# Expert weights loaded in four quarters, and slot inputs ahead of the logits on TensorE

**Trace summary.** One profiled execution on the slowest core, in us unless ns is written; L12 is line 12 of the kernel. 1 busy time (PEld: TensorE's weight loads), 2 busy tenths in 40 slices (PEclk: granted clock), 3 DMA queues, 4 the chain that ended last, 5 costly groups with the idle time before them and its releaser, 6 DMA issues.

```text
span 992.2 us, 20638 instructions
## 1 busy us (share of the span) xinstructions
PE 871.5 (88%) x6068; PEld 357.8 (36%) x6068; DVE 783.0 (79%) x2366; ACT 683.1 (69%) x1012; POOL 756.3 (76%) x1179
## 2 busy tenths in 40 slices
PE   4569999999999989998999899999999987897974
PEld 2222233343433333432333343333333323364553
DVE  6676788898888878988898789898989853667845
ACT  0248877868686768786777677777777885733563
POOL 3998888898989787988898888989898731335544
PEclk8559999999999999999999999999999998998988
DMA  4354344466666556564656464656567564587992
GB/s 110 80 96 91 81 103 101 96 128 129 120 138 120 121 112 138 117 137 96 143 108 143 92 122 116 136 117 139 117 131 141 118 136 100 147 220 198 298 337 102
DMA packets 328025, 130.81 MB, mean 132 GB/s; under 512 B 280032, under 2 KB 323840, under 8 KB 327936
## 3 DMA queue, kind: packets, MB, share of 16 engines
q1 hardware_dynamic: 317152, 120.23, 55.2%
q10 hardware_dynamic: 10784, 9.58, 3.0%
HBM read 37.49 MB, written 25.17 MB: 63 GB/s over the span
## 4 chain that ended last, share of the span: by engine, by line
POOL 31%; PE 21%; issue 20%; ACT 13%; DVE 9%; DMA 2%; SPq 2%; POOLq 1%; ACTq 0%; DVEq 0%
POOL rn L517 11%; ACT res L679 10%; PE coll_ps L878 5%; PE f L904 4%; PE score L861 3%; POOL rstd L517 3%; PE b L970 2%; PE f L1015 2%; POOL yrstd L517 2%; POOL xrn L517 2%; POOL value_acc L575 2%; DMA xnT<-xn_parts 1%; POOL var_eps L539 1%; POOL v L529 1%; DVE obn L1630 1%
## 5 line engine op out<-in xcount | busy, mean ns | idle before, releaser
L679 ACT ACTIVATE res<-score 128x1024 f32<-128x1024 f32 x512 | 489.4, 1028 | 143.5 <-PE score L861 142.6
L517 POOL TENSOR_TENSOR rn<-sums,minus_half 128x32 f32<-128x32 f32 x64 | 360.8, 5638 | 6.7 <-DVE sums L1297 6.7
L878 PE MATMUL coll_ps<-res,vpad 128*32 128x512 f32 x2048 | 272.9, 606 | 0.0
L861 PE MATMUL score<-stack 64*128 64x512 f16 x1024 | 172.2, 388 | 37.8 <-ACT res L679 34.8
L861 PEld LDWEIGHTS score<-stack 64*128 64x128 f16 x1024 | 42.3, 93 | 218.7 <-ACT res L679 166.2
L904 PE MATMUL f<-wqk_hi,zT 128*128 128x512 f16 x256 | 92.9, 405 | 2.4 <-ACT gate_q L750 1.3
L517 POOL TENSOR_TENSOR xrn<-xss,minus_half 128x1 f32<-128x1 f32 x64 | 38.2, 597 | 57.2 <-DVE xss L1396 57.2
L904 PE MATMUL f<-wv_hi,zT 128*128 128x272 f16 x256 | 59.8, 296 | 17.3 <-DVE v_raw L1277 12.1
L878 PEld LDWEIGHTS coll_ps<-res,vpad 128*32 128x32 f32 x2048 | 43.3, 108 | 78.0 <-issue 66.2
L970 PE MATMUL b<-wo,coll 128*128 128x256 f32 x248 | 70.1, 405 | 0.0
L523 POOL TENSOR_TENSOR yvar<-ymv,ln_eps 128x1 f32<-128x1 f32 x64 | 15.2, 238 | 61.2 <-DVE ymv L1367 60.5
(11 more groups left out here) (196 smaller groups left out, 1755.4 us busy)
## 6 DMA issues: line engine op xcount, KB each, us to landing
xs<-in_L_attn_x_dram SPq DMA_DIRECT2D x64, 128.0 KB, 3.1
xr<-in_L_attn_x_dram SPq DMA_DIRECT2D x64, 128.0 KB, 2.3
x_scratch<-x SPq DMA_DIRECT2D x64, 128.0 KB, 2.0
combine_scratch<-combT SPq DMA_DIRECT2D x16, 512.0 KB, 3.4
out_dram<-res ACTq DMA_DIRECT2D x16, 512.0 KB, 5.1
stack<-x_scratch SPq DMA_DIRECT2D x8, 512.0 KB, 6.2
stack<-combine_scratch SPq DMA_DIRECT2D x8, 512.0 KB, 6.8
res<-x_scratch SPq DMA_DIRECT2D x8, 512.0 KB, 6.1
```

The lines of the kernel that those rows point to most:

```text
L517: return nc.gpsimd.tensor_tensor(dst, src, minus_half[:, 0:n], ALU.pow)
L679: nc.scalar.activation(res[:, u, 2 * t:2 * t + 2, :], score_ps[t][:, :, :], ACT.Tanh, bias=-THRESH * SHARP / 2, scale=SHARP / 2).then_inc( ...
L861: last = nc.tensor.matmul(score_ps[t][:, odd, :], stack[rows, b % 2, 1, pair, k * P:(k + 1) * P], stack[rows, b % 2, 0, pair, :], start=Tr ...
L878: last = nc.tensor.matmul(coll_ps[32 * q:32 * q + 32, :], vpad[:, b % 2, k, pair, HD * odd:HD * odd + 2 * HD], res[:, 2 * (w // 2) + q // ...
```

**Starting point.**

| what | number |
| --- | --- |
| time, median of three runs | 994.72 us |
| the profiled execution: its own time | 994.02 us |
| its span in the profile | 992.2 us |
| TensorE busy | 871.5 us (88%) |
| VectorE / ScalarE / GpSimd busy | 783.0 / 683.1 / 756.3 us |
| TensorE busy from 500 to 780 us | 263.31 of 280 us |
| TensorE busy from 820 to 840 us, and its granted clock | 16.13 of 20 us, 0.81 of full |
| longest total wait of TensorE from 200 to 780 us | for ScalarE's sigmoids, 23.2 us in 45 waits |
| a slot with slot inputs in mid-kernel: logits' last matmul starts on TensorE | 419.18 us, takes 0.27 us |
| the same slot: VectorE starts to scale these logits | 423.29 us |
| loads of the expert weights w1 and w2 | 4 of 512 KB, 6.1 us from issue to landing |

**Task.**

```python
# attention: 16 heads of 16, q and k normalised per head
resonance = sigmoid((q @ k.T - THRESH) * SHARP)
collapse  = (resonance * gate_q[:, None] * gate_k[None, :]) @ v
x = layernorm(x + collapse @ Wo + bo)
# soft mixture of experts: E = 16 experts, S = 16 slots each, hidden width 64
logits   = (unit(xn) * scale) @ unit(mu)               # xn = layernorm(x), per row
dispatch = softmax(logits, over experts)
combine  = softmax(logits, over all experts and slots)
slot_in  = dispatch.T @ xn                             # the slot inputs
h        = gelu(slot_in @ w1[e] + b1[e])
slot_out = h @ w2[e] + b2[e]
x = layernorm(x + combine @ slot_out)
```

**Patch.** Three things move, and nothing is computed otherwise.

1. SyncE: w1 goes in two halves and w2 in two halves, one each at the end of slots 61, 62, 63 and 64 of SyncE's list, behind the transpositions, the stores and the loads of that slot; in slot 64 that is still ahead of the first two batches' loads. The two loads of b1 move to the end of slot 32. w2 gets a semaphore of its own, on which the first output layer waits; the hidden layer waits for w1 and b1.
2. TensorE: within a slot the order "projection of v, logits, gates, slot inputs, first weighted sum" becomes "slot inputs, projection of v, gates, first weighted sum, logits".
3. VectorE: in every fourth slot the gating of values (`gate_values`) comes ahead of the evacuation of the weighted sums (`gate_sums`) of the batch before.

```diff
-                def load_experts():
-                    sp.wait_ge(sc_ready, 8 * TC * (B - 1))
-                    sp.wait_ge(gate_ready, 2 * (B - 1))
-                    for k in range(KC):
-                        sp.dma_start(w1s[:, k, :, :], w1.rearrange("e (k p) h -> k p e h", p=P)[k]).then_inc(expert_loaded, 16)
+                def load_experts(part):
+                    if part == 0:
+                        sp.wait_ge(sc_ready, 8 * TC * (B - 1))
+                        sp.wait_ge(gate_ready, 2 * (B - 1))
+                    if part < KC:
+                        sp.dma_start(w1s[:, part, :, :], w1.rearrange("e (k p) h -> k p e h", p=P)[part]).then_inc(expert_loaded, 16)
+                    if part == 0:
+                        sp.wait_ge(qn_ready, NCH)
+                        for i in range(2):
+                            sp.dma_start(qk[16 * i:16 * i + 16, 0, 0:D], b2).then_inc(b2_loaded, 16)
+                    if part >= KC:
+                        i = part - KC
+                        sp.dma_start(w2s[HF * i:HF * i + HF, :, :], w2.rearrange("(a i) h d -> i h a d", i=2)[i]).then_inc(w2_loaded, 16)
+
+                def load_expert_bias():
                     for i in range(2):
-                        rows = slice(HF * i, HF * i + HF)
-                        sp.dma_start(b1_col[rows, :], b1.rearrange("(a i) h -> i h a", i=2)[i],
+                        sp.dma_start(b1_col[HF * i:HF * i + HF, :], b1.rearrange("(a i) h -> i h a", i=2)[i],
                                      allow_slow_non_contiguous=True).then_inc(expert_loaded, 16)
-                        sp.dma_start(w2s[rows, :, :], w2.rearrange("(a i) h d -> i h a d", i=2)[i]).then_inc(expert_loaded, 16)
-                    sp.wait_ge(qn_ready, NCH)
-                    for i in range(2):
-                        sp.dma_start(qk[16 * i:16 * i + 16, 0, 0:D], b2).then_inc(b2_loaded, 16)
...
                 def slot(i, s):
                     j = s % TC
-                    if s == NCH - 3:
-                        load_experts()
                     if chunk_ok(s - 6):
                         transpose_xn(i, s - 6)
...
+                    if s == NCH // 2:
+                        load_expert_bias()
+                    if NCH - 3 <= s <= NCH:
+                        load_experts(s - (NCH - 3))
                     if s == NCH:
                         load_batch(0)
                         load_batch(1)
...
# TensorE, slot()
                     if attn and j == 1:
                         sum_values(i, b)
+                    if j == 1 and batch_ok(b - 3):
+                        slot_inputs(i, s, b - 3)
                     if chunk_ok(s + 7):
                         project_v(i, s + 7)
+                    if attn and j in (0, 2):
+                        gates(i, s)
+                    if attn:
+                        weighted_sum(i, s, 0)
                     if chunk_ok(s - 6):
                         logits(i, s - 6)
-                    if attn and j in (0, 2):
-                        gates(i, s)
-                    if j == 1 and batch_ok(b - 3):
-                        slot_inputs(i, s, b - 3)
-                    if attn:
-                        weighted_sum(i, s, 0)
...
# TensorE, hidden_layer and output_layer (the same count in hidden_gelu on ScalarE)
-                            pe.wait_ge(expert_loaded, 16 * (KC + 4))
+                            pe.wait_ge(expert_loaded, 16 * (KC + 2))
...
                     if b == 0:
+                        pe.wait_ge(w2_loaded, 32)
                         pe.wait_ge(b2_step, 6)
...
# VectorE, slot()
+                    if chunk_ok(s + 4):
+                        gate_values(i, s + 4)
                     if j == 0 and batch_ok(b - 1):
                         gate_sums(i, b - 1, 1)
-                    if chunk_ok(s + 4):
-                        gate_values(i, s + 4)
```

More of the change, by code:

```diff
@@ L347, in seq_block_kernel @@
         expert_loaded, b2_loaded, b2_step = sem("expert_loaded"), sem("b2_loaded"), sem("b2_step")
+        w2_loaded = sem("w2_loaded")
         hidden_zero = sem("hidden_zero")
@@ L775, in hidden_gelu @@
                     if g == 0 and a == 0:
-                        act.wait_ge(expert_loaded, 16 * (KC + 4))
+                        act.wait_ge(expert_loaded, 16 * (KC + 2))
                         act.wait_ge(hidden_zero, 3)
```

**After the run.** The edit saved 0.87% of the run time.

The changed kernel takes 986.59 us (median of 4, 986.08 to 987.82), the kernel before 994.84 us beside it (993.53 to 995.17). That is 8.25 us less; the ratio is 0.9913, interval 0.9899 to 0.9926, or 0.9% faster. A second comparison, on another occasion, gave 986.77 against 995.16 us, ratio 0.9910 (0.9886 to 0.9935).

What follows compares the result with a forecast made beforehand. TensorE sets the pace in the middle; in slot 61 loads, transpositions and TensorE are serial. Sum: 994.7 - 10.1 (slot 61) - 1.2 (slot 65) + 1.5 (new waits) = 984.9, rounded to 984.5 us, range 980.5 to 989.5.

Steps and rivals of the forecast that it cites:

- 7.9 us of wait, 1.4 and 0.8 us of half clock in slot 61, 10.1 in all: Slot 61: TensorE's 7.9 us wait and the half clock behind it (slot inputs 1.4, logits 0.8) vanish, 10.1 us.
- The half clock goes with the wait: Slot 61: TensorE no longer comes back at half clock, which made slot inputs 4.18 us instead of 2.78.
- 1.2 us of net gain in slot 65: Slot 65: 3.74 us of slot inputs fall into the wait for xnT, less about 2.5 us for the last quarter.
- 1.5 us of new short waits, in slots 62 to 64 and for the first output layer: Slots 62 to 64 and first output layer: waits while a quarter is on its way, 1.5 us of loss.
- 0 us for the new order in the loop: Middle of the kernel: TensorE's work is only permuted and later logits cost next to nothing, counted as 0.
- The slower case: Each quarter delays its next transposition 6.25 us, about half uncovered; half clock returns; 997 us; chance of slower 0.03.

**Why the prediction was right, and where its sum was off.**

The main cause of the measured gain: in slot 61 SyncE no longer issues eight expert loads (8.8 us of issuing, 2 MB) ahead of the DMA transposition that TensorE's logits need. Before, the transposition's input was ready at 809.03 us, it was issued at 817.04 and landed at 823.3; TensorE stood still for 7.91 us and then ran at half clock. After, it is issued 0.02 us after its input is done and nothing waits. Slot 61 fell from 22.33 to 12.39 us. With only that transposition put ahead of the unsplit block of loads, and nothing else changed, slot 61 took 12.28 us and the kernel 985.07 us, ratio 0.9908, as much as the whole change gives (0.9913, 986.59 us).

Each of the two kernels was profiled twice, and the edited kernels once each. The steps of the forecast, one by one:

- **7.9 us of wait, 1.4 and 0.8 us of half clock in slot 61, 10.1 in all.** Right: 9.94 us in the first pair of profiles, 9.55 in the second. The change of the loads alone brings it (slot of 12.28 us); the new order on TensorE alone leaves a wait of 3.95 us and a slot of 19.10 us, and its kernel has the ratio 0.9985.
- **The half clock goes with the wait.** Right: from 820 to 840 us the granted clock rose from 0.81 to 1.00, the 24 matmuls of the slot inputs from 4.18 us to 2.78. The half level is 1.2 GHz. The Trainium skill's page "TensorE: Matmul & The Clock Gate", section "Why this matters for your kernels", advises against idle gaps of TensorE in the middle of a kernel, because they bring the half clock back; the trace agrees, with the 7.91 us gap and the 4.18 us behind it.
- **1.2 us of net gain in slot 65.** This step was wrong. I let the slot inputs vanish under TensorE's wait for the transposition (3.7 us gained) and took off 2.5 us for the last quarter of the weights, which is loaded ahead of it. From slot 65 to the last store the kernel got longer instead: 122.28 and 123.12 us against 121.92 and 122.03.
  - The quarter cost more than forecast. With only the loads changed this stretch took 125.02 us, 3.0 more. In the whole change the transposition was issued 0.9 us later in the slot and landed after 9.06 us instead of 7.03.
  - The slot inputs did run under the wait, but TensorE then went on with other work at half clock: the output projection took 2.00 us instead of 1.13. From slot 65's logits to the end of that slot (marked by ScalarE's copy of the transposed logits) the first pair of profiles gained 2.7 us, the second 1.0.
  - Slot 66 passed on little of it: from slot 65's logits to slot 66's the first pair took 10.4 us instead of 11.4. The transposition of slot 66 needs an input that VectorE writes only behind the scaling of slot 65's logits, so with this order of VectorE's list it is not issued before slot 65's transposition has landed; and it took 7.04 us to land instead of 5.2. TensorE waited 2.23 us for it instead of 0.55 (1.00 instead of 0.20 in the second pair). With the quarter loaded a slot earlier SyncE's list was full up to that transposition, the wait was 3.77 us, and the stretch took 122.08 us.
  - Without a quarter in the way the new order gained nothing in this stretch: 123.25 us with the order alone, 122.08 with the quarter moved, against 121.92 to 122.03 with the old order. Only beside the quarter did it save 1.9 to 2.7 us.
- **1.5 us of new short waits, in slots 62 to 64 and for the first output layer.** They did not come: these slots took 30.15 us against 30.14, and the first output layer waits 0.99 us for ScalarE in both kernels. Splitting the weights has a small use here: with all of them in one block behind the transposition they took 30.79 us.
- **0 us for the new order in the loop.** Too low: it costs about 1.4 us. The changed kernel reached slot 61 later than the kernel before, by 2.0 and 2.5 us. Part of this is the half clock after the ends of the hardware loop's passes of 8 slots, which varies with every order (6.8 us of it in both profiles of the kernel before, 10.2 in both of the changed one, 17.1 with the old order and only the transposition moved). The rest is the order's: in the slots that run at full clock (7 to 22 and 41 to 60) all four profiles with the new order are longer than all four with the old one, by 0.6 and 0.8 us in the mean. TensorE is busy longer there (229.3 us instead of 227.8 in slots 41 to 60), while the single matmuls take the same (603 ns for one of the weighted sums, 383 for the scores), so the added time is not in the single matmuls. VectorE now waits for logits, 3.0 us in 4 waits between 200 and 780 us, where the old order shows none. Which of these sets the 1.4 us was not tested.
- **The slower case** (the quarters delay the transpositions behind them by half of 6.25 us each, 997 us) did not come. The quarters go at the end of SyncE's list for the slot, 5.6 us and more ahead of the next transposition; only the last one, with four batch loads behind it, met one.

Forecast 984.5 us, measured 986.6. The mechanism that carries the gain was right, and its size to within 0.6 us. That the rest came out so close is in part luck: 1.5 us set aside for waits that did not come made up for the 1.2 us that slot 65 did not give, and the loop's 1.4 us was not in the sum. The profiled executions differ by 7.5 and 6.0 us in span, the medians by 8.25 and 8.4; both profiles of the kernel before had little half clock in the loop, which fits, but what the other executions had is not known.

**What to carry to other kernels.**

Look at what stands ahead of each small, urgent transfer in the list of the engine that issues it. Here a block of prefetches, first read 37 us after the last of them was issued, cost 10 us by standing before one transposition whose input was ready, and moving that one line was worth the whole change. When a reorder fills a wait on a transfer, follow the next transfer too: its input or its place in the list may hang on the first one, and the wait moves one slot on. A shift of 2 us in stretches that should not have changed needs several profiles of either kind: cut them into stretches at full clock and stretches with half clock, and compare like with like.

**What the runs showed of the hardware.**

- Issuing is not free and not constant. In slot 61 before, SyncE needed 8.79 us to issue eight loads: 2.77 us for the first one of b1, 0.64 us for the second one, which has the same form, and 0.63 us for half of w2. In the changed kernel the same DMA transposition (`combT`) took 1.79 us to issue in the quiet slot 61 and 6.88 us in slot 65, behind 2.5 MB of loads.
- The transposition into `xnT`, which lands after 2.9 us in the median, took 6.3 us behind 2 MB, 7.03 behind four batch loads and 9.06 us behind these and a quarter. The Trainium skill's page "DMA: Bandwidth & Descriptors", section "Two DMAs through the same engine are not ordered", says that descriptors in one queue of one DMA engine start in order; the landing times agree with an urgent transfer waiting its turn behind the bulk.
- At the end of a pass of the hardware loop VectorE stood still for 2.5 to 2.9 us in every profile, and the profile shows nothing that it waited for:

```profile
558.51 0.69 DVE L1285 SCALAR_TENSOR_TENSOR qk<-f,qk_bias 128x512 f32<-128x512 f32 x1 [2.63 <-issue]
```
```profile
559.67 0.43 PE L992 MATMUL b<-ident,logit 128*128 128x128 f32 x2 [2.40 <-DVE y L1360]
```

  Both are rows of the kernel before. TensorE waits 2.4 us behind it, three times in the loop. The half clock follows often and not always: behind 19 of the 24 such waits of 2.3 to 2.7 us in the eight profiles. In the second profile of the changed kernel TensorE waited 2.42 us at 562.35 us and ran on at full clock.
